# Fewer, longer runs of probability-value products in a fused cross-attention, attention and feed-forward kernel

### Which function is being tuned?

```python
def reference(x, ctx_1024, mask, ...):
    x = x + cross_attention(layernorm(x), ctx_1024, ctx_1024, mask, ...)   # 16 heads of 32, 1601 keys
    x = x + attention(layernorm(x), ...)                                   # rotary queries and keys, 64 rows
    x = x + ffn(layernorm(x), ...)                                         # ternary weights, 8-bit activations
    return x

def cross_attention(q, k, v, mask, w_q, b_q, w_k, b_k, w_v, b_v, w_o, b_o):
    query, key, value = (split_heads(a @ w.T + b) for a, w, b in ((q, w_q, b_q), (k, w_k, b_k), (v, w_v, b_v)))
    scores = jnp.einsum('bhqd,bhkd->bhqk', query, key) / np.sqrt(32)
    attn = jax.nn.softmax(jnp.where(mask == 0, -1e9, scores), axis=-1)
    x = jnp.einsum('bhqk,bhkd->bhqd', attn, value)      # the products that the change moves
    return merge_heads(x) @ w_o.T + b_o
```

### What was edited?

In the first batch each half of the heads has its thirteen chunks in one run, where it had two runs of seven and six. In the second batch the first half's chunks 0 to 9 stand between the last two fills, and after the last fill come the second half's chunks 0 to 11, the first half's 10 to 12, and the second half's last. Nothing else moves, and no arithmetic changes.

```diff
     (0, 1): [...
-             ("exp", 2), ("weigh", (0, 7)), ("tile", 1), ("fill", 25), ("turn", 1), ("exp", 3), ("fill", 26), ("turn", 2),
-             ("fill", 27), ("turn", 3), ("fill", 28), ("tile", 2), ("fill", 29), ("weigh", (7, CH)),
-             ("outputs", 0), ("fill", 30), ("tile", 3), ("fill", 31), ("late", (0, 7)), ("fill", 32),
-             ("late", (7, CH)), ("outputs", 1), ("fill", 33)],
+             ("exp", 2), ("tile", 1), ("fill", 25), ("turn", 1), ("exp", 3), ("fill", 26), ("turn", 2),
+             ("fill", 27), ("turn", 3), ("fill", 28), ("tile", 2), ("fill", 29), ("weigh", (0, CH)),
+             ("outputs", 0), ("fill", 30), ("tile", 3), ("fill", 31), ("late", (0, CH)), ("outputs", 1), ("fill", 32),
+             ("fill", 33)],
     (1, 1): [...
-             ("turn", 3), ("root table", 0), ("fill", 53), ("round", 5), ("ternary", 4), ("ternary", 5), ("weigh", (0, 7)), ("fill", 54),
-             ("ternary", 6), ("centre rows", 0), ("round", 7), ("fill", 55), ("ternary", 7), ("late", (0, 8)),
-             ("centre", 0), ("fill", 56), ("value weights", 0), ("fill", 57),
-             ("weigh", (7, 12)), ("late", (8, 12)), ("weigh", (LAST, CH)), ("outputs", 0), ("late", (LAST, CH)),
+             ("turn", 3), ("root table", 0), ("fill", 53), ("round", 5), ("ternary", 4), ("ternary", 5), ("fill", 54),
+             ("ternary", 6), ("centre rows", 0), ("round", 7), ("fill", 55), ("ternary", 7),
+             ("centre", 0), ("fill", 56), ("weigh", (0, 10)), ("value weights", 0), ("fill", 57), ("late", (0, 12)),
+             ("weigh", (10, CH)), ("outputs", 0), ("late", (LAST, CH)),
              ("outputs", 1)],
```

### What did one profiled run look like?

One profiled execution on the slowest core, in us unless ns is written; L12 is line 12 of the kernel. 1 busy time (PEld: TensorE's weight loads), 2 busy tenths in 40 slices (PEclk: granted clock), 3 DMA queues, 4 the chain that ended last, 5 costly groups with the idle time before them and its releaser, 6 DMA issues.

```text
span 289.5 us, 5730 instructions; the slowest of 8 cores (276.1 to 289.5 us)
## 1 busy us (share of the span) xinstructions
PE 263.4 (91%) x2421; PEld 198.4 (69%) x2421; DVE 169.1 (58%) x360; ACT 143.3 (49%) x183; POOL 43.7 (15%) x40
## 2 busy tenths in 40 slices
PE   6898999999999999999999998899935998796895
PEld 2777876987758888777788766688834776472344
DVE  1555767653478543346644573653599447767792
ACT  3556476973315855214799635655022434161741
POOL 1110100000000000000000005200761543365010
PEclk9799999999999999999999999689975999999799
DMA  5999991002050323079950366259476192790001
GB/s 130 291 309 248 371 292 59 0 3 72 2 143 1 94 55 93 2 234 280 297 209 2 104 194 164 121 153 268 161 250 261 59 388 102 172 414 32 2 0 36
DMA packets 14856, 43.95 MB, mean 152 GB/s; under 512 B 3824, under 2 KB 7664, under 8 KB 10864
## 3 DMA queue, kind: packets, MB, share of 16 engines
q1 hardware_dynamic: 14832, 43.60, 47.8%
HBM read 43.07 MB, written 0.52 MB: 151 GB/s over the span
## 4 chain that ended last, share of the span: by engine, by line
PE 67%; DMA 8%; issue 7%; DVE 7%; SPq 4%; ACT 3%; POOL 3%; POOLq 0%; DVEq 0%; ACTq 0%
PE PS L349 16%; PE PS L350 14%; PE PS L354 14%; PE PS L416 8%; DMA wk_raw<-in_xw_k 5%; PE PS L401 5%; PE PS L440 4%; DMA aw_q<-in_aw_q 3%; PE PS L588 3%; SPq L1122 2%; POOL down_in L1113 2%; PE PS L459 1%; PE PS L604 1%; DVE prob L827 1%; ACT prob L707 1%
## 5 line engine op out<-in xcount | busy, mean ns | idle before, releaser
L349 PE MATMUL PS<-wv_hi,c_hi 128*128 128x512 f32 (+1 forms) x104 | 45.0, 433 | 5.1 <-issue 5.1
L349 PE MATMUL PS<-c_hi,wk_hi 128*128 128x512 f32 (+2 forms) x128 | 46.0, 366 | 3.0 <-ACT c_hi L693 2.3
L350 PE MATMUL PS<-c_hi,wk_lo 128*128 128x512 f32 (+2 forms) x128 | 43.8, 348 | 0.0
L350 PE MATMUL PS<-wv_hi,c_lo 128*128 128x512 f32 (+1 forms) x104 | 42.8, 412 | 0.0
L354 PE MATMUL PS<-c_lo,wk_hi 128*128 128x512 f32 (+2 forms) x128 | 34.2, 349 | 0.0
L354 PE MATMUL PS<-wv_lo,c_hi 128*128 128x512 f32 (+1 forms) x104 | 33.9, 408 | 0.0
L827 DVE CUSTOM_DVE_ANT_0 prob<-PS,nmask,nmax 128x402 f32<-128x402 f32 x48 | 27.7, 633 | 10.4 <-PE PS L401 10.2
L1113 POOL TENSOR_SCALAR again<-again,wscale 128x2048 f32<-128x2048 f32 x5 | 11.3, 2272 | 142.9 <-DMA again<-in_w_gate 142.9
L349 PEld LDWEIGHTS PS<-c_hi,wk_hi 128*128 128x128 f32 x128 | 24.7, 193 | 11.9 <-issue 4.2
L349 PEld LDWEIGHTS PS<-wv_hi,c_hi 128*128 128x128 f32 (+1 forms) x104 | 20.2, 194 | 14.8 <-issue 6.6
L635 ACT ACTIVATE v_sb<-PS 128x512 f32<-128x512 f32 (+1 forms) x20 | 11.9, 597 | 35.1 <-PE PS L354 34.9
(11 more groups left out here) (198 smaller groups left out, 381.9 us busy)
## 6 DMA issues: line engine op xcount, KB each, us to landing
c_raw<-in_ctx SPq DMA_DIRECT2D x8, 512.0 KB, 6.6
gate_in<-in_w_gate SPq DMA_DIRECT2D x4, 1024.0 KB, 19.8
up_in<-in_w_up SPq DMA_DIRECT2D x4, 1024.0 KB, 9.3
down_in<-in_w_down SPq DMA_DIRECT2D x4, 1024.0 KB, 10.5
again<-in_w_up SPq DMA_DIRECT2D x3, 1024.0 KB, 10.3
up_in<-in_w_down SPq DMA_DIRECT2D x2, 1024.0 KB, 8.0
kT<-in_w_down SPq DMA_DIRECT2D x2, 1024.0 KB, 7.9
again<-in_w_gate SPq DMA_DIRECT2D x2, 1024.0 KB, 5.2
```

The lines of the kernel that those rows point to most:

```text
L349: pe.matmul(psum, lh, rh, start=(half == 0 and i == 0), stop=False)
L350: pe.matmul(psum, ll, rh, start=False, stop=False)
```

### What were the times without the change?

| | before |
|---|---|
| median of 3 runs | 290.06 us (289.53 to 290.88) |
| profiled execution: time, span of the slowest core | 291.55 us, 289.5 us |
| spans of the eight cores | 276.1 to 289.5 us |
| TensorE matmul busy, share of the span | 263.4 us, 91% |
| VectorE, ScalarE, GpSimd busy | 169.1, 143.3, 43.7 us |
| chain that ended last | TensorE 67%, DMA 8%, issue 7%, VectorE 7% |
| probability-value products (L440) in the chain | 4% of the span |

### What did the forecast say?

The prediction took TensorE to bound the kernel where the change acts. From 290.1 us it took 0.7 us for the first batch and 3 us for the second batch's end: 286.4 us, range 282.8 to 290.6.

### What happened to the run time?

Run time went up by 1.6%.

| | before | after |
|---|---|---|
| median, timed together | 290.47 us (4 runs, 289.53 to 294.23) | 294.27 us (4 runs, 293.90 to 296.46) |
| ratio of means, before without its run of 294.23 us | 1 | 1.0158, 95% interval 1.0089 to 1.0226 |
| span of the slowest core, profiled | 289.5 us | 291.9 us |
| spans of the eight cores | 276.1 to 289.5 us | 282.2 to 291.9 us |
| TensorE busy | 263.4 us | 263.9 us |

The change made the kernel slower by about 4.6 us (1.58% of 290). TensorE does the same 2,421 matmuls in the same busy time; what grew is time in which it stands.

The account below looks back on a forecast made before the run.

Parts of the forecast that it names:

- The first batch: First batch: two of four runs of probability-value products fewer, 0.35 us each, 0.7 us gained on the path.
- The end of the second batch: Second batch's end: earlier value projections, q load no longer gating, last products about 2 us earlier; 3 us gained.
- The first two: Second batch's end: last value projection ends near 220 us; q load starts some 7 us sooner and no longer gates.
- The third: Second batch's end: last products only about 2 us earlier, as ScalarE's emptying of the last chunks sits behind other work.
- The stop that was to be saved: Ahead of the last two value projections: TensorE stood 5.08 us; now chunk 11's projection follows chunk 10's at once.
- The other side: Last burst of sixteen chunks: a stall like that of 5.08 us, ending near 292 us; slower by over 0.5%: 0.15.

### Why was the prediction wrong?

The forecast was 286.4 us: 0.7 us from fewer switches in the first batch and 3 us at the end of the second. The kernel took 294.27 us, 1.0158 of before.

**The main cause.** TensorE's instructions arrive in packets of 256. A run of probability-value products uses one up in 1.8 to 1.9 us, and with the change the next one could be used only 3.5 to 4.7 us after the last border in the first batch and 6.5 to 8.2 us in the last run of the second, so TensorE stops at the border. Every core stops for 1.4 to 2.6 us in the first run of thirteen chunks (on the slowest core no other engine works meanwhile), and for 4.5 to 6.2 us in the last run of sixteen. These stops stand 2,304 instructions apart, 9 times 256, and move with the packets' borders when instructions are put in front. In the traces of eleven kernels all 108 stops of over 0.5 us that no wait of the program explains, behind the first 90 us, stand at such borders, and TensorE goes on 1.1 to 1.6 us after a packet has landed (0.75 us in one). The clock falls behind the stops: 0.73 on the mean of the 6.2 us behind the first. The second batch has a second cause, VectorE and GpSimd at work at once, told below.

The Trainium skill, in "Runtime: NRT & Kernel Launch", section "Instruction fetch mechanics", says that instruction memory is refilled in blocks of 16 KiB or 256 instructions; the trace agrees, with 19 packets of 16,384 bytes and stops at multiples of 256. It calls the cost of crossing such a border "mostly hidden"; here that holds at most of the borders, and in these runs the measurement decides: 2.0 us hidden by nothing.

**The first batch.** The step read: two of four runs fewer, 0.35 us each, 0.7 us gained on the path. This step failed. It priced a switch and took the price of an instruction as the same in a run of any length. The two rows behind it were runs of 112 and 96 matmuls, 224 and 192 instructions, each under one packet; a run of 208 matmuls has 416. With the borders moved so that no stop falls there, the gain is 0.4 us (34.8 us for a stretch of TensorE's work of 35.2). With the stop the stretch takes 36.5 to 39.2 us. The change in the first batch alone made the kernel 0.68% slower (0.12 to 1.24%). That the stop carries all of this was shown in TensorE's timeline and not in the kernel's time: two kernels with the first batch's change, one with the stop and one without, came out at 1.0096 and 1.0079 of before, the latter with its changed stretch begun 2.5 us later than before, ahead of all that the order changes.

**The end of the second batch.** Three things were said. The first two, that the last value projection would end near 220 us and that the q weights' load would stop holding up ScalarE's split, came about in the main: with the change in the second batch alone the projection ended at 220.7 us on the slowest core, with both batches changed, and so with the first batch's delay in it, at 223.8, against 227.9 before; and the q weights' load left the chain. The third, that the last products would end 2 us earlier, is the other step that failed: they ended at 233.4 us against 230.5 on the slowest cores, and with the change in the second batch alone at 227.3 against 224.6 on the mean of the eight. The last run holds 512 instructions and stops in its middle. Even without the stop the outputs could have started only 1.0 us sooner on the slowest core with the change in the second batch alone (2.5 us with both batches changed), since VectorE centres the output weights in front of them, and with the change in the second batch alone that takes 4.6 to 4.7 us in six of eight cores and 3.6 and 5.7 in the others. Before, it took 1.7 us on the slowest core and two others, 2.7 on one and 4.7 to 4.8 on four. ScalarE's high part of the value weights used to wait behind the late projection; freed of it, it lets GpSimd split the value weights beside the centring. With the stop taken away alone (five chunks of the last run left out and five slow matmuls in their place) four cores took 1.0 us more than before, no gain. With GpSimd's split held back behind the centring as well, the kernel took 0.9965 of before (0.9932 to 0.9998), where the change in the second batch alone took 1.0057 (1.0030 to 1.0084). What holding GpSimd back brings with the stop left in was not measured.

The Trainium skill, "GPSIMD Engine Reference", section "Key points", says that GpSimd shares its SBUF interfaces with VectorE and contends with some of VectorE's instruction forms. The trace agrees in kind: 1.7 us apart, 3.6 to 5.7 us together.

**The stop that was to be saved.** The 5.08 us in which TensorE stood ahead of the last two value projections were taken as time that the new order gives back. It was a packet's stop too, and it was covered: with 32 tiny matmuls put at the start of the kernel before it vanished from all cores, the last value projection ended 3.8 us sooner on their mean, TensorE waited 2.62 us for ScalarE and 2.19 us for VectorE on the slowest core instead, and the kernel took 1.0026 of before (0.9990 to 1.0062).

**The other side, as named.** The prediction's rival was a stall like that of 5.08 us in the last burst of products, ending near 292 us. It is what came about in the second batch, which alone cost 0.57%; a stop in the first batch was not named. The rival was given too little weight: the chain of before already had 5.08 us of "issue" behind 128 such matmuls, and the question what ends such a wait was not asked.

### What carries over to other kernels?

Count the instructions between packet borders, weight loads with them, and add up what TensorE takes for each 256. In these kernels 1.8 to 2.9 us for 256 meant a stop in nearly every core and 4.7 to 5.5 us, late in the second batch, a stop of up to 1.1 us in some, while 256 instructions of projections went through. A run shorter than one packet isn't safe by its length: one of 112 matmuls stopped for up to 1.1 us where a border fell into it. An idle time marked "issue" deserves a count from the last one, and if the distance is a multiple of 256, try to mix the run with slow work or use fewer instructions, and don't merge it. Taking the stop away need not pay: look first at the engine that comes next in line. Here ScalarE and VectorE stood within 3 us behind it.

### What did the runs show of the hardware?

- A run of 416 or 512 instructions lay in three packets: it ran through the first border inside it and stopped at the second. In the first batch, with the queues going quiet, that stop was 1.1 to 3.4 us over all kernels that had it. In the second, with loads under way, the stops at the end of 256 instructions of these products were 1.7 to 6.2 us (0.3 us in one core and none in another).
- The packet that ended a stop had started 0.8 to 3.1 us after TensorE passed the border before in the first batch, and up to 5.9 us after it in the second. TensorE went on 1.1 to 1.6 us after the landing, in one case 0.75.
- The clock pays again: behind the 2.0 us stop it was 0.73 over 6.2 us. The output projection took 3.7 us at clock 1.00 in six cores of the kernel before, and 5.0 to 6.2 us at 0.59 to 0.74 in all eight with the change. Waits for other engines did the same: in the kernel before with 32 tiny matmuls at its start it took 5.1 to 6.7 us at 0.54 to 0.72, with no packet's stop right ahead of it.
- VectorE's centring of 128 x 512 float32 four times took 1.67 us alone and 4.70 us beside GpSimd's subtraction.
- The two cores of a pair (0 and 1, 2 and 3, and so on) differ by 7 to 10 us in nearly every run of the kernel before, either one ahead; the kernel's time is that of the one behind.
